# Expert stage of a cross-attention and mixture-of-experts kernel: tiles of two sizes, results returned to their tokens tile by tile

### What is the reference?

```python
def _expert(x, w_up, w_down):                     # 256 -> 1024 -> 256
    h = jax.nn.gelu(jnp.einsum('bsh,hf->bsf', x, w_up), approximate=False)
    return jnp.einsum('bsf,fh->bsh', h, w_down)
shared_out = _expert(x, shared_up[0], shared_down[0])
probs = jax.nn.softmax(jnp.einsum('bsh,he->bse', x, router_w), axis=-1)
top_k_prob, top_k_idx = jax.lax.top_k(probs, 2)
onehot = jax.nn.one_hot(top_k_idx, 8, dtype=x.dtype)
gates = jnp.einsum('bsk,bske->bse', top_k_prob, onehot)
for e in range(8):
    routed_out = routed_out + gates[..., e:e + 1] * _expert(x, routed_up[e], routed_down[e])
return shared_out + routed_out + x
```

### Which lines change?

The routed rows are laid out in units of 256. With 8,192 routed rows and eight experts there are at most 39 units; the kernel works them off as 12 tiles of 512 rows and 15 of 256 (`Tile`, `big`, `small`), then the two late shared tiles. A small tile has four steps, each of two blocks of 128 hidden columns. A row of `xs` has four more values, among them the address of its token; from these VectorE computes for each tile where its results go (`address`), and GpSimd scatters them there from one of two `y_sb` buffers (`give_back`). The results of a batch then lie next to each other and come with one plain load. The residual rows are loaded batch by batch between the other loads, the loads of shared tiles are issued ahead of the experts' weights, and the two best experts are found by two passes of maximum over 8 values instead of comparisons of all pairs. The buffers of `rows` and the number of stages for the scatter into `xs` stay; the zero fill of `xs` has the same 64 pieces, smaller ones.

```diff
-        self.TILES = (2 * self.B * self.N + self.E * (self.N - 1)) // self.N
+
+
+        self.U = self.N // 2
+        self.UNITS = (2 * self.B * self.N + self.E * (self.U - 1)) // self.U
+        self.BIG = (2 * self.B * self.N // self.U - self.E) // 2
+        self.SMALL = self.UNITS - 2 * self.BIG
+        self.DW = self.D + 4
...
+        def shared(b):
+            return Tile(T=b, c0=FT * b, u=b % 2, wu=0, batch=b, parts=b // 2)
+
+
+        def big(k, i):
+            return Tile(T=k * 2 + (HEAD + i), c0=k * (2 * FT) + FT * (HEAD + i), u=i, wu=1 - i, r=k * 2 + i, k=k)
+
+        def small(k, i):
+            return Tile(T=k * 2 + (HEAD + BIG + i), c0=k * FT + (FT * (HEAD + BIG) + 4 * i), u=i, wu=1 - i, half=True,
+                        r=k * 2 + (BIG + i), k=k + BIG // 2)
+
+        def late(n):
+            u = (ROUTED + n) % 2
+            return Tile(T=HEAD + ROUTED + n, c0=FT * (HEAD + BIG + n) + 4 * SMALL, u=u, wu=1 - u, r=ROUTED + n, k=(ROUTED + n) // 2,
+                        batch=HEAD + n, parts=HEAD // 2)
+
+        def is_late(t):
+            return t.r is not None and t.batch is not None
+
+        def weights_of(t):
+
+            return t.k + (1 if t.u == 0 else 0)
+
+        def tiles(eng, body):
+            for b in range(HEAD - 1):
+                body(shared(b), shared(b + 1))
+            body(shared(HEAD - 1), big(0, 0))
+            with eng.Fori(0, BIG // 2 - 1) as k:
+                body(big(k, 0), big(k, 1))
+                body(big(k, 1), big(k + 1, 0))
+            body(big(BIG // 2 - 1, 0), big(BIG // 2 - 1, 1))
+            body(big(BIG // 2 - 1, 1), small(0, 0))
+            with eng.Fori(0, SMALL // 2) as k:
+                body(small(k, 0), small(k, 1))
+                body(small(k, 1), small(k + 1, 0))
+            body(small(SMALL // 2, 0), late(0))
+            body(late(0), late(1))
+            body(late(1), None)
...
+            load_up(0, shared_up[0])
+            load_part(0, 0)
+            load_down(0, shared_down[0])
+            load_part(1, 1)
+            load_acc(0)
+            for b in range(HEAD - 2):
+                sp.wait_ge(s_up, FT * (b + 1))
+                load_part(b + 2, b % 2)
+                load_acc(b + 1)
+                if b == 1:
+
+                    sp.wait_ge(s_table, 1)
+                    sp.wait_ge(s_wlo, FT)
+                    for i in range(2):
+                        e = expert(i)
+                        load_up(i, routed_up[e])
+                        load_down(i, routed_down[e])
+            for b in range(HEAD - 1, B):
+                load_acc(b)
+            sp.wait_ge(s_scatall, 1)
+            for i in range(2):
+                load_rows(row_of(i, False), i, False)
+
+            def refill(r, i, half):
+
+                sp.wait_ge(s_wlo, r * FT + (FT + FT // 2))
+                e = expert(r + 2)
+                at = row_of(r + 2, half)
+                load_up(i, routed_up[e])
+                sp.wait_ge(s_wlo, r * FT + 2 * FT)
+                load_down(i, routed_down[e])
+                sp.wait_ge(s_tr, r + 1)
+                sp.wait_ge(s_dest, r + 1)
+                load_rows(at, i, half)
+
+            with sp.Fori(0, BIG // 2 - 1) as k:
+                for i in range(2):
+                    refill(k * 2 + i, i, False)
+            with sp.Fori(0, SMALL // 2) as k:
+                for i in range(2):
+                    refill(k * 2 + (BIG - 2 + i), i, True)
+            refill(ROUTED - 3, 0, True)
+            for n in range(LATE):
+                r = ROUTED - 2 + n
+                sp.wait_ge(s_wlo, FT * r + FT + FT // 2)
+                load_up(r % 2, shared_up[0])
+                sp.wait_ge(s_wlo, FT * r + 2 * FT)
+                load_down(r % 2, shared_down[0])
+
+                sp.wait_ge(s_up, small(SMALL // 2, 0).c0 if n == 0 else late(0).c0)
+                load_part(HEAD + n, r % 2)
+            sp.wait_ge(s_back, 64 * BIG + 32 * SMALL)
             for b in range(B):
-                sp.dma_start(acc[:, b * QT:(b + 1) * QT], start[b].rearrange("(p t) d -> p t d", p=P)).then_inc(s_accin, 16)
-
-            sp.wait_ge(s_idx, 1)
-            sp.wait_ge(s_wlo, FT)
-
-            load_expert(0, 0)
-            load_expert(1, 1)
-            with sp.Fori(0, HEAD // 2 - 1) as h:
-                for i in range(2):
-                    b = h * 2 + i
-                    sp.wait_ge(s_up, FT * b + FT)
-                    load_shared(b + 2, i)
-            sp.wait_ge(s_scatall, 1)
-            load_rows(0, 0)
-            load_rows(1, 1)
-
-            def store(r):
-                sp.wait_ge(s_y, HEAD + r + 1)
-                sp.dma_start(ys[r].rearrange("(p t) d -> p t d", p=P), y_sb[:]).then_inc(s_yout, 16)
-
-            with sp.Fori(0, TILES // 2 - 1) as k:
-                for i in range(2):
-                    r = k * 2 + i
-                    sp.wait_ge(s_wlo, FT * (r + 2))
-                    load_expert(r + 2, i)
-                    sp.wait_ge(s_tr, r + 1)
-                    load_rows(r + 2, i)
-                    store(r)
-            for r in range(TILES - 3, TILES):
-                sp.wait_ge(s_wlo, FT * (r + 2))
-                load_expert(r + 2, r % 2)
-                sp.wait_ge(s_tr, r + 1)
-                load_rows(r + 2, r % 2)
-                store(r)
-            sp.wait_ge(s_yout, 16 * (TILES + 1))
...
+                if b >= 2:
+                    sp.wait_ge(s_comb, b - 1)
+                src = ys[2 * (b * N + 1):2 * (b * N + N + 1)]
+                sp.dma_start(gat[b % 2], src.rearrange("(p t n) d -> p t n d", p=P, n=2)).then_inc(s_gat[b % 2], 16)
+                if b >= 2:
+                    sp.dma_start(out[b - 2].rearrange("(p t) d -> p t d", p=P), acc[:, (b - 2) * QT:(b - 1) * QT]).then_inc(s_out, 16)
+            for b in range(B - 2, B):
+                sp.wait_ge(s_comb, b + 1)
+                sp.dma_start(out[b].rearrange("(p t) d -> p t d", p=P), acc[:, b * QT:(b + 1) * QT]).then_inc(s_out, 16)
...
-            pool.wait_ge(s_yout, 16 * (TILES + 1))
-            for b in range(B):
-                i = b % 2
-                if b >= 2:
-                    pool.wait_ge(s_comb, b - 1)
-                for t in range(QT):
-                    for n in range(2):
-                        pool.indirect_dma_start(gat[i][n][:, t], None, ys.rearrange("r n d -> (r n) d"),
-                                                bass.IndirectOffsetOnAxis(ap=idx[n][:, b * QT + t:b * QT + t + 1], axis=0)
...
+            pool.sem_inc(s_free, 2)
+
+            def give_back(t):
+                pool.wait_ge(s_dest, t.r + 1)
+                pool.wait_ge(s_y, t.T + 1)
+                for q in range(QT // 2 if t.half else QT):
+                    pool.indirect_dma_start(ys, bass.IndirectOffsetOnAxis(ap=dest[t.u][:, q:q + 1], axis=0),
+                                            y_sb[t.u][:, q], None).then_inc(s_back, 16)
+                pool.wait_ge(s_back, 64 * (t.r + 1) if not t.half else 64 * BIG + 32 * (t.r + 1 - BIG))
+                pool.sem_inc(s_free, 1)
+
+            for r in range(BIG):
+                give_back(big(r // 2, r % 2))
+            for j in range(SMALL):
+                give_back(small(j // 2, j % 2))
...
+            def up_product(t, f):
+
+                read = t.c0 + (f - 3)
                 if not isinstance(read, int) or read > 0:
                     pe.wait_ge(s_hhi, read)
-                n = 0
-                for k in range(KD):
-                    for wp, xp in ((0, 0), (0, 1), (1, 0)):
-                        last = pe.matmul(hp[f % 4][:], up[wu][:, wp, k * F + f * P:k * F + (f + 1) * P], xT[u][:, xp, k],
-                                         start=n == 0, stop=n == 3 * KD - 1)
-                        n += 1
+                for h in range(2 if t.half else 1):
+                    g = 2 * f + h if t.half else f
+                    to = hp[f % 4][:, U * h:U * h + U] if t.half else hp[f % 4][:]
+                    n = 0
+                    for k in range(KD):
+                        for wp, xp in ((0, 0), (0, 1), (1, 0)):
+                            last = pe.matmul(to, up[t.wu][:, wp, k * F + g * P:k * F + (g + 1) * P],
+                                             xT[t.u][:, xp, k, 0:U if t.half else N], start=n == 0, stop=n == 3 * KD - 1)
+                            n += 1
...
+            def body(t, n):
+                rows_next = n is not None and n.parts is None
+                if rows_next and t.half:
+                    transpose_rows(n)
+                for f in range(2, t.steps):
+                    up_product(t, f)
+                    down_product(t, f - 2)
+                    if t.batch == 0 and f == 6:
                         rank_rows()
-                    if f == 3 and nxt == "routed":
-                        transpose_rows(n, 1 - u, k)
-                if nxt == "shared":
-                    pe.wait_ge(s_shT[1 - u], 16 * k + 16)
-                elif nxt == "routed":
```

(271 more changed lines are left out.)

283 lines of the change are left out of this document (128 added, 155 removed).

### What did one profiled run look like?

One profiled execution on the slowest core, in us unless ns is written; L12 is line 12 of the kernel. 1 busy time (PEld: TensorE's weight loads), 2 busy tenths in 40 slices (PEclk: granted clock), 3 DMA queues, 4 the chain that ended last, 5 costly groups with the idle time before them and its releaser, 6 DMA issues. The chain is left out here.

```text
span 2487.4 us, 41760 instructions
## 1 busy us (share of the span) xinstructions
PE 2353.9 (95%) x14080; PEld 1633.6 (66%) x14080; DVE 1823.3 (73%) x2453; ACT 1422.7 (57%) x2168; POOL 288.1 (12%) x279
## 2 busy tenths in 40 slices
PE   3999999999999999999999999967999999999991
PEld 3565555655565665665655555546888898988981
DVE  4898888888889789789889888845245555555553
ACT  4676566566567567567567557623345555555550
POOL 2010010000010001001001001005700000000046
PEclk7999999999999999999999999988999999999995
DMA  6235235235334324424433523536424344343334
GB/s 235 76 100 171 72 112 169 83 88 178 90 87 154 114 87 132 136 69 130 142 93 101 170 80 110 166 125 243 156 75 152 109 144 139 114 152 122 131 115 148
DMA packets 147445, 315.13 MB, mean 127 GB/s; under 512 B 34992, under 2 KB 63280, under 8 KB 145328
## 3 DMA queue, kind: packets, MB, share of 16 engines
q1 hardware_dynamic: 135856, 279.65, 35.2%
q0 software_dynamic: 11392, 33.04, 3.9%
HBM read 191.51 MB, written 85.46 MB: 111 GB/s over the span
## 5 line engine op out<-in xcount | busy, mean ns | idle before, releaser
L731 ACT ACTIVATE probs<-scores 128x1024 f32<-128x1024 f32 x514 | 499.1, 1024 | 460.6 <-PE scores L576 410.7
L679 PE MATMUL pv_ps<-probs,v_nat 128*64 128x512 f32 x2048 | 496.1, 605 | 0.0
L968 DVE TENSOR_TENSOR p_sum<-p_sum,probs 128x1024 f32<-128x1024 f32 x384 | 469.5, 1223 | 6.8
L864 DVE TENSOR_SCALAR probs<-probs 128x2048 f32<-128x2048 f32 x257 | 317.7, 1236 | 171.3 <-ACT probs L731 171.2
L576 PE MATMUL scores<-q_split,k_split 64*128 64x512 f32 x3084 | 425.6, 408 | 0.9 <-ACT probs L731 0.4
L1431 DVE TENSOR_TENSOR hid_split<-hid,hid_split 128x512 fp32r<-128x512 f32 x238 | 165.1, 693 | 355.2 <-ACT hid_split L1382 355.2
L576 PEld LDWEIGHTS scores<-q_split,k_split 64*128 64x128 f32 x3084 | 270.2, 185 | 228.0 <-issue 182.0
L1328 PEld LDWEIGHTS yp<-down,hid_split 128*128 128x128 f32 x2976 | 388.3, 191 | 36.6 <-issue 9.4
L1309 PE MATMUL hp<-xT,up 128*128 128x512 f32 x1488 | 391.9, 399 | 19.3 <-DMA xT<-normedT 9.8
L1328 PE MATMUL yp<-down,hid_split 128*128 128x256 f32 x2976 | 399.5, 284 | 5.9 <-DVE acc L1541 4.9
L1381 ACT ACTIVATE hid<-hp 128x512 f32<-128x512 f32 x248 | 148.2, 598 | 357.8 <-PE hp L1309 357.8
(11 more groups left out here) (169 smaller groups left out, 2252.2 us busy)
## 6 DMA issues: line engine op xcount, KB each, us to landing
kT_swap<-kT SPq DMA_DIRECT2D x264, 128.0 KB, 2.3
w<-wpack SPq DMA_DIRECT2D x66, 512.0 KB, 3.9
raw<-L_ffn_routed_up SPq DMA_DIRECT2D x23, 1024.0 KB, 5.1
raw<-L_ffn_routed_down SPq DMA_DIRECT2D x23, 1024.0 KB, 7.7
rden<-rden_rows SPq DMA_DIRECT2D x128, 128.0 KB, 2.9
ctx_parts<-stage SPq DMA_DIRECT2D x32, 512.0 KB, 3.3
ctxs<-ctx_parts SPq DMA_DIRECT2D x16, 1024.0 KB, 6.9
sorted_rows<-zero POOLq DMA_DIRECT2D x64, 184.0 KB, 2.4
```

The source lines that it names most:

```text
L679: last = pe.matmul(pv_ps[64 * head:64 * head + 64], v_nat[p // 2 % 2][:, j, cols:cols + 64], probs[:, j % PROBS, head], start=j == 0, stop ...
L731: act.activation(probs[:, j % PROBS], scores[j % 2][:], ACT.Exp, scale=float(HD) ** -0.5).then_inc(s_exp, 1)
L864: v.tensor_scalar(pr, pr, EXP_LO, EXP_HI, ALU.max, ALU.min).then_inc(s_clip, 2)
L968: v.tensor_tensor(to, to, probs[:, j % PROBS], ALU.add).then_inc(s_add, 1)
```

### How long did it take before?

| | before |
|---|---|
| median of 3 runs | 2489.19 us (2488.84 to 2490.15) |
| the profiled execution | 2489.14 us, span 2487.4 us |
| TensorE busy | 2353.9 us (95%) |
| VectorE / ScalarE / GpSimd busy | 1823.3 / 1422.7 / 288.1 us |
| results copied to `y_sb`, 23 times | first at 1868.4, last at 2389.3 us |
| wait of the first `gat` gather for the stores of `y_sb` | until 2393 us |
| 64 indirect gathers | 65.4 us busy, 1.02 us each |
| load of `xT` from `normedT` on the chain of waits | 24.81 us from 1716.62 |
| mean granted TensorE clock | 0.974 |

### Did it help?

New time over old: 0.9743, so faster.

The changed kernel takes 2425.24 us (median of 8 runs, 2422.73 to 2428.48) against 2489.21 us before (8 runs): ratio 0.9743, 95% interval 0.9733 to 0.9754, so 64 us faster. The forecast was 2368 us.

The account below looks back on a forecast made before the run. TensorE was taken to bound the routed stage. From 2489 us, 83 (routed work), 34 (tail) and 13 (start) came off and 9 (small tiles) was added: 2368 us, range 2348 to 2396.

Parts of the forecast that it names:

- less work for TensorE in the routed tiles: Routed stage: 12 tiles of 512 rows and 15 of 256 replace 23 of 512; 83 us of TensorE work leave.
- a shorter tail without the gathers: After the last routed result: plain loads replace 64 gathers, five of eight combines run inside late tiles; 34 us gained.
- a start without a wait: From 1730 to 1740 us: residual rows now go first, routing loses four 3.3 us passes; about 13 us gained.
- a half tile costs half: TensorE, routed products: a 256-column product costs 0.118 us, a 512-column one 0.232 us.
- the price of a small tile: Small routed tiles: VectorE needs about 9.5 of 12 us to split a whole expert; 0.6 us lost per tile, 9 us.
- The durations used: VectorE in small tiles: a weight pass over 1,024 columns takes about 1.2 us, when 512 take 0.685 us.
- The other side that was named: Small tiles held to 23.7 us by weights, rows, returned results: 180 us back, about 2540 us; slower was given 0.02.

### Why the gain was half of what was forecast

The forecast was 2368 us, 121 less than before; measured were 2425.2 us, 64 less. It had three terms: less work for TensorE in the routed tiles, a shorter tail without the gathers, and a start without a wait.

**The gain comes from fewer rows, from the tail and from the start: 30, 25 and 10 us.** The first is what is left of the largest term. 23 tiles of 512 rows became 12 of 512 and 15 of 256, 3.5 tiles of 23.7 us less: 83 us of TensorE work, as forecast. That on TensorE a half tile costs half was right too: when nothing waits, 12 products of 256 columns take 1.42 to 1.45 us after the change, 1.42 to 1.43 before it. With the wait described below removed by another order of two passes, a small tile took 12.3 us, where half a large one is 11.9, and the routed tiles gained 76 us instead of 30.

**The step that failed is the price of a small tile.** The forecast added 0.6 us for each of the 15 small tiles, 9 us in all, for the whole expert that each must still load and split. Measured were 3.5 us each (15.4 where 11.9 would be half a large tile), 53 us in all. The forecast counted VectorE's work and had it right (9.5 us of the 12; 9.1 measured with the passes reordered). It asked when the last weight pass is needed, which is one over the down weights, and 0.6 us was about enough for that: TensorE waited 0.24 us for it. It did not ask the same of the up weights. In a large tile their split ends with the fourth of eight passes (a pass is one operation of ScalarE and one of VectorE over a stretch of the weights), and from the hidden result that this pass stands behind TensorE still has three down and two up products, some 7 us, before the next tile's first up product. In a small tile the passes are twice as wide, and the split of the up weights ends with the pass that goes with the tile's last step and stands behind that step's own hidden result. From the last up product it is 0.6 us for the first gelu, then 0.6 + 0.95 + 1.24 us through ScalarE and VectorE, while TensorE has only one down product of 1.42 us left: a gap of 28.9/14 = 2.1 us.

**The gap costs more than its length.** Behind every second gap the granted clock fell to 0.50, that is 1.2 GHz, and three groups of products took 2.02 + 2.56 + 1.49 us instead of 1.68 + 1.42 + 1.45: 1.5 us more, 0.8 us a tile. Gap and clock make 2.9 of the 3.5 us. The wait of 0.24 us for the down weights and the slow first products behind each wait (1.68 where 1.43 is the rule) are about the rest. The Trainium skill, TensorE: Matmul & The Clock Gate, section "HAM oscillation — how this bites in real kernels", describes a loop whose waits for DMAs let the clock fall again and again. This trace agrees that repeated waits cost clock (0.50 after every second gap), here with VectorE and not a DMA behind them, and with gaps of 2.1 us where that loop waits some 3 to 5.

**It was the order and not the amount.** With all the work kept, and only the two passes over the up weights arranged so that the next tile's first two products need just the earlier one, the kernel took 2378.2 us instead of 2425.2, at 12.3 us a small tile and a clock of 1.00. With the order kept and nearly all of the split left out it took 2383.1 us. With 16 large and 7 small tiles, the same rows on TensorE, it took 2395.8 us. The DMA engines moved 223 GB/s in the reordered kernel and 171 in the changed one, so they had not held it.

**The durations used were right.** VectorE's pass over 1,024 columns was put at 1.2 us and took 1.22 to 1.23. The Trainium skill, VectorE: DVE Perf Modes, section "The TRN2 errata — SBUF-src ops pay a fixed extra latency per instruction", gives an add of two fp32 tensors as (N + 151)/0.96 ns. An estimate by that for 1,024 columns is 1.224 us, and the trace agrees.

**The tail gained 25 us, forecast 34.** That 64 gathers behind the last result vanish was right: from TensorE's last product to the end it took 53 us before and 23.4 after. The forecast had 19 there, for four combines (VectorE's weighted additions of the returned results), one addition and one store. It left out the loads of these results: 1 MB each took 7.0 us (median), with two buffers, and VectorE waited for them three times, up to 3.7 us. That is argued from the trace, not tried. The other five us of the shortfall were a combine placed between the last product of the first late tile and the addition that frees its accumulator: TensorE waited 4.3 us, and its next two groups took 2.90 and 2.44 us instead of some 1.4 each. With that combine and the two after it moved, TensorE ended 5.1 us sooner behind the last routed result, and the tail was 4.8 us shorter; 2.1 of these lie in a last load that took 7.00 instead of 9.14 us, for a reason that wasn't tried.

**The start gained 10 us, forecast 13.** The forecast named residual rows as what TensorE waited for from 1730 to 1740 us in the kernel before; the trace names the load of `xT`, the normalized rows of a shared tile (9.8 us). That load now goes ahead of the experts' weights, and TensorE no longer stands there (10.00 of 10 us busy). But it stands 9.4 us up to 1715.06, for an addition that comes behind the routing on VectorE, and of that routing the new table of tiles takes 8.2 us (1705.50 to 1713.69). The forecast had called its 13 us "partly spent on the longer tile table"; the size wasn't tried by itself.

**The other side that was named,** small tiles held to the 23.7 us of a large one by loads and returned results, did not come: they took 15.4 us, and neither loads nor scatters are among what TensorE waited for in these tiles.

The sum: 44 us missing in the routed tiles, 9 in the tail, 3 at the start make 56 of the 57 us between 2368 and 2425.

### What carries over to other kernels?

When a stage's tile is halved, but a part of its preparation is not, check every handover between engines at the tile's boundary, not only the busy shares: here VectorE was busy about 60% of the time in the small tiles and still set the pace, because one pass hung on the last step of the tile before. Ask for each first product which part of the prepared data it really reads, and prepare that first. And price a gap on TensorE with what the clock does behind it, read from a stretch with the same gaps.

### What did the runs show of the hardware that was not expected?

In the changed kernel TensorE stood still for 2.1 us fifteen times, 15.4 us apart. Behind every second of these gaps, 30.8 us from one to the next, the granted clock fell to 0.50 (1.2 GHz), and not behind those between. It was still 1.00 during the gap and for about 1 us of products behind it (gap up to 2187.4, clock down from 2188.5 us). The 36 products behind such a gap took 6.07 instead of 4.55 us. With seven small tiles instead of fifteen, three of seven gaps had it, again 30.8 us apart. Shorter waits did not: with nearly all of the split left out TensorE waited at most 0.7 us at these places (8.5 us in 14 times), with the passes reordered at most 0.8 us before its down products (3.7 us in 15 times), and the granted clock was 1.00 from 2114 to 2304 us in both. Why it was every second gap, no run shows.
